# A selective-state-space layer and a Hadamard feed-forward layer: second LayerNorm by token halves, late weight rotation in three places, w_down tiles loaded first

**Profiler page.** One profiled execution on the slowest core, in us unless ns is written; L12 is line 12 of the kernel. 1 busy time (PEld: TensorE's weight loads), 2 busy tenths in 40 slices (PEclk: granted clock), 3 DMA queues, 4 the chain that ended last, 5 costly groups with the idle time before them and its releaser, 6 DMA issues. The chain is left out here.

```text
span 393.7 us, 5887 instructions; the slowest of 8 cores (384.8 to 393.7 us)
## 1 busy us (share of the span) xinstructions
PE 338.1 (86%) x2060; PEld 275.8 (70%) x2060; DVE 271.6 (69%) x461; ACT 198.9 (51%) x368; POOL 151.1 (38%) x203
## 2 busy tenths in 40 slices
PE   1468799999999999999769697966598699999994
PEld 1458677777777677788548694645473699999993
DVE  2468986899799967996996335999746445344324
ACT  2455465459533664367435467323345475566531
POOL 3256253213231213133646345762103067555640
PEclk9959899999999999998988699867599898999999
DMA  6990331050000370007000160000299536554201
GB/s 188 321 303 37 107 73 14 0 161 0 1 2 0 107 215 0 2 0 109 0 0 1 28 216 8 7 0 2 52 304 383 195 103 220 161 163 130 57 0 53
DMA packets 21444, 36.65 MB, mean 93 GB/s; under 512 B 4648, under 2 KB 6440, under 8 KB 20904
## 3 DMA queue, kind: packets, MB, share of 16 engines
q1 hardware_dynamic: 19016, 34.42, 27.8%
q0 software_dynamic: 2400, 1.87, 3.0%
HBM read 32.67 MB, written 4.92 MB: 95 GB/s over the span
## 5 line engine op out<-in xcount | busy, mean ns | idle before, releaser
L1060 PE MATMUL pj<-xt_hi,w_hi 128*128 128x256 f32 (+4 forms) x240 | 93.2, 388 | 15.0 <-ACT dt_heads L657 6.9
L1062 PE MATMUL pj<-xt_hi,w_lo 128*128 128x256 f32 (+4 forms) x240 | 84.5, 352 | 0.0
L1061 PE MATMUL pj<-xt_lo,w_hi 128*128 128x256 f32 (+4 forms) x240 | 84.3, 351 | 0.0
L1060 PEld LDWEIGHTS pj<-xt_hi,w_hi 128*128 128x128 f32 (+1 forms) x240 | 48.5, 202 | 24.3 <-issue 14.3
L619 ACT ACTIVATE raw<-pj 128x512 f32<-128x512 f32 (+1 forms) x46 | 23.5, 510 | 64.4 <-PE pj L1062 64.1
L1061 PEld LDWEIGHTS pj<-xt_lo,w_hi 128*128 128x128 f32 (+1 forms) x240 | 48.6, 203 | 8.3 <-issue 3.7
L1062 PEld LDWEIGHTS pj<-xt_hi,w_lo 128*128 128x128 f32 (+1 forms) x240 | 48.2, 201 | 5.8
L831 DVE SCALAR_TENSOR_TENSOR even_blocks<-raw,scan_vectors,even_blocks 128x256 f32<-128x256 f32 (+1 forms) x84 | 47.0, 623 | 0.2
L464 POOL COPY halo<-raw 128x3 f32<-128x3 f32 x46 | 14.0, 306 | 68.4 <-ACT odd_blocks L620 41.7
L831 DVE SCALAR_TENSOR_TENSOR odd_blocks<-raw,scan_vectors,odd_blocks 128x512 f32<-128x512 f32 x54 | 38.4, 774 | 0.1
L1653 PE MATMUL gu_ps<-xt_hi,gu_w_hi 128*128 128x256 f32 x128 | 36.7, 287 | 0.9 <-DVE xt_lo L1570 0.9
(11 more groups left out here) (232 smaller groups left out, 747.7 us busy)
## 6 DMA issues: line engine op xcount, KB each, us to landing
gu_w_raw<-in_w_gate SPq DMA_DIRECT2D x16, 256.0 KB, 3.8
gu_w_raw<-in_w_up SPq DMA_DIRECT2D x16, 256.0 KB, 4.0
dn_w_raw<-rotated_dram SPq DMA_DIRECT2D x16, 256.0 KB, 2.7
u_tiles<-in_u SPq DMA_DIRECT2D x3, 1024.0 KB, 10.7
odd_blocks<-in_w_in SPq DMA_DIRECT2D x10, 256.0 KB, 11.3
odd_blocks<-in_w_out SPq DMA_DIRECT2D x2, 1024.0 KB, 8.2
odd_blocks<-in_w_down SPq DMA_DIRECT2D x8, 256.0 KB, 7.9
rotated_dram<-odd_blocks SPq DMA_DIRECT2D x8, 256.0 KB, 2.9
```

The source lines that it names most:

```text
L1060: nc.tensor.matmul(dst, w_hi[:, n, k, 0:m], hi[:, k], start=(k == 0), stop=False)
L1061: nc.tensor.matmul(dst, w_hi[:, n, k, 0:m], lo[:, k], start=False, stop=False)
L1062: ins = nc.tensor.matmul(dst, w_lo[:, n, k, 0:m], hi[:, k], start=False, stop=(k == KD - 1))
```

**Starting point.**

| what | value |
|---|---|
| time, median of 3 runs | 392.61 us (390.74 to 392.77) |
| profiled execution, its own time | 395.51 us |
| span of its slowest core (core 4; the profile is of this core) | 393.7 us |
| spans of the eight cores | 384.8 to 393.7 us, granted TensorE clock 0.916 to 0.938 |
| TensorE matmul busy (PE) | 338.1 us (86%) |
| VectorE, ScalarE, GpSimd busy | 271.6, 198.9, 151.1 us |
| w_down tiles (`odd_blocks<-in_w_down`), issue to landing | 7.9 us median, 8 of 256 KB |
| rotated tiles stored (`rotated_dram<-odd_blocks`) | 2.9 us median, 8 of 256 KB |
| rotated tiles read back (`dn_w_raw<-rotated_dram`) | 2.7 us median, 16 of 256 KB |
| ScalarE's table load ahead of the first Silu (L1493) | 315.50 us, 1.28 us long |
| first Silu (L1493); end of its remainder on VectorE (L1582) | starts 317.61; 319.58 us |

**Task.**

```
x = x + mamba(layernorm(x))                 # 2048 tokens, width 512, inner width 1024
    # ... scan gives y and the gate z ...
    yg = y * silu(z)
    yn = yg * rsqrt(mean(yg * yg) + 1e-5) * norm_weight
    return yn @ out_proj_w.T
x = x + ffn(layernorm(x))
    x = fwht(x * SU_ug) / 64                # Walsh-Hadamard transform over 512
    up, gate = x @ W_up.T * ..., x @ W_gate.T * ...      # 512 -> 2048 each
    h = fwht(silu(gate) * up * SU_dp) / 64  # transform over 2048
    return h @ W_down.T * ...               # 2048 -> 512
```

**Patch.** The last four output tiles are computed for the first token half and then for the second, instead of both halves tile by tile; the gate's mean square is computed ahead of the first half's last tile. Each half then has its own residual sum, statistics, root and normalisation, in that order on VectorE, first half before second, and the addition of epsilon moves from GpSimd to VectorE. GpSimd begins its weight remainders after both halves are normalised. TensorE transposes the first half, does late products 0 to 3, transposes the second half, does products 4 to 6, then the input rotation, then product 7, whose result goes to the bank of the second half's output. ScalarE's copies of the late products stand in the corresponding places. SyncE issues the eight w_down loads ahead of all gate/up weight loads (two tiles of which came first before). The first gate/up block waits for seven late copies, the first down product for all eight.

```diff
--- before.py
+++ after.py
@@ -1361,6 +1361,9 @@
 
         D_AHEAD = 2
 
+        def late_bank(n):
+            return (gu_ps[0], gu_ps[1], dn_ps[0], dn_ps[1])[n % 2 + 2 * (n == LATE - 1)]
+
         def sign(i, k):
             return -1 if bin(i & k).count("1") % 2 else 1
 
@@ -1368,11 +1371,9 @@
         def _(sp):
             sp.dma_start(x1[:], a["u"][TOK0[NBK]:].rearrange("(t p) d -> p t d", p=P)).then_inc(residual_and_late_in, 16)
             wd, ro = (w.rearrange("(p b) c -> p b c", b=NI) for w in (w_down, rotd))
-            for e in range(2):
-                load_gu(sp, e)
             for n in range(LATE):
                 sp.dma_start(spare[:, n, :], wd[:, EARLY + n, :]).then_inc(residual_and_late_in, 16)
-            for e in range(2, GU_RAW):
+            for e in range(GU_RAW):
                 load_gu(sp, e)
             sp.wait_ge(residual_and_late_in, 16 * (1 + LATE))
             for n in range(LATE):
@@ -1422,10 +1423,10 @@
             pool.wait_ge(ms_done, 2)
             nc.gpsimd.tensor_tensor(g_rs[:], ms[:], neg_half[:], ALU.pow).then_inc(g_rs_done, 1)
 
-            pool.wait_ge(var_ready, OT)
-            nc.gpsimd.tensor_scalar(ve[:], mv[:, :, 1], EPS, None, ALU.add).then_inc(root_step, 1)
-            pool.wait_ge(root_step, 1)
-            nc.gpsimd.tensor_tensor(rs[:], ve[:], neg_half[:], ALU.pow).then_inc(rs_ready, 1)
+            for i in range(OT):
+                pool.wait_ge(root_step, i + 1)
+                nc.gpsimd.tensor_tensor(rs[:, i:i + 1], ve[:, i:i + 1], neg_half[:, i:i + 1], ALU.pow).then_inc(rs_ready, 1)
+            pool.wait_ge(xn_done, OT)
             for e in range(NI):
                 low_weights(e)
                 if e >= D_AHEAD:
@@ -1446,7 +1447,7 @@
             def high_down(n):
                 if n == 0:
 
-                    act.wait_ge(out_done, TI)
+                    act.wait_ge(out_done, TI - YR + OT)
                 act.wait_ge(dn_in[n % DN_RAW], 16 * (n // DN_RAW + 1))
                 if n >= DRING:
                     act.wait_ge(dn_done, n - DRING + 1)
@@ -1466,16 +1467,24 @@
             nc.scalar.activation(ms[:], n_ps[:, 0:OT], ACT.Copy, scale=1.0 / DI).then_inc(ms_done, 1)
             high_weights(0)
             high_weights(1)
-            for n in range(LATE):
+
+            def take_late(n):
                 act.wait_ge(late_ps, n + 1)
-                nc.scalar.activation(spare[:, n, :], gu_ps[n % 2][:], ACT.Copy).then_inc(late_done, 1)
+                nc.scalar.activation(spare[:, n, :], late_bank(n)[:], ACT.Copy).then_inc(late_done, 1)
+
+            for n in range(LATE - 4):
+                take_late(n)
             for k in range(KD):
                 act.wait_ge(xnt_ps, k // 2 + 1)
                 nc.scalar.activation(f_hi[:, k, :], xt_ps[k // 2][:, k % 2 * OWN:(k % 2 + 1) * OWN], ACT.Copy,
                                      scale=su_ug[:, k:k + 1]).then_inc(xt_hi_done, 1)
+            take_late(LATE - 4)
+            take_late(LATE - 3)
+            take_late(LATE - 2)
             for o in range(KD):
                 act.wait_ge(xh_ps, o + 1)
                 nc.scalar.activation(xh_hi[:, o, :], hr_ps[o % 2][:, 0:OWN], ACT.Copy).then_inc(xh_hi_done, 1)
+            take_late(LATE - 1)
             high_weights(2)
 
             def high_rotated(e):
@@ -1534,23 +1543,29 @@
                     nc.vector.tensor_scalar(s_gate, s_gate, float(DM) ** -0.5, None, ALU.mult).then_inc(consts_set, 1)
                     nc.vector.scalar_tensor_tensor(s_up, s_up, float(DM) ** -0.5, su_dp, ALU.mult, ALU.mult).then_inc(consts_set, 1)
                     chain.inc(nc.vector.tensor_scalar(wsc, wsc, float(INTER) ** -0.5, None, ALU.mult))
-            dve.wait_ge(out_done, TI)
             dve.wait_ge(g_rs_done, 1)
             dve.wait_ge(residual_and_late_in, 16 * (1 + LATE))
-            for i in range(OT):
+
+            def norm(i):
+                dve.wait_ge(out_done, TI - YR + 1 + i)
                 nc.vector.scalar_tensor_tensor(x1[:, i, :], o_ps[i][:], g_rs[:, i:i + 1], x1[:, i, :], ALU.mult, ALU.add)\
                     .then_inc(x1_done, 1)
-            for i in range(OT):
                 dve.wait_ge(x1_done, i + 1)
-                chain.inc(nc.vector.bn_stats(stats[:, i, :], x1[:, i, :]))
-            for i in range(OT):
-                chain.wait(dve, OT - 1 - i)
+                chain.link(dve, nc.vector.bn_stats(stats[:, i, :], x1[:, i, :]))
                 nc.vector.bn_aggr(mv[:, i, :], stats[:, i, :]).then_inc(var_ready, 1)
-            dve.wait_ge(rs_ready, 1)
-            dve.wait_ge(var_ready, OT)
-            for i in range(OT):
+                dve.wait_ge(var_ready, i + 1)
+                nc.vector.tensor_scalar(ve[:, i:i + 1], mv[:, i, 1:2], EPS, None, ALU.add).then_inc(root_step, 1)
+
+            def apply(i):
+                dve.wait_ge(rs_ready, i + 1)
+                dve.wait_ge(var_ready, i + 1)
                 nc.vector.tensor_scalar(xn[:, i, :], x1[:, i, :], mv[:, i, 0:1], rs[:, i:i + 1], ALU.subtract, ALU.mult)\
                     .then_inc(xn_done, 1)
+
+            norm(0)
+            apply(0)
+            norm(1)
+            apply(1)
 
             def low_rotated(e):
                 dve.wait_ge(r_hi_done, e + 1)
@@ -1594,38 +1609,53 @@
 
         @block.tensor
         def _(pe):
-            def out_tile(t):
+            def out_half(t, i):
                 wo_hi, wo_lo = (w[:, out_slot(t)].rearrange("p k m -> p (k m)") for w in (w_hi, w_lo))
                 pe.wait_ge(lo_done, t + 1)
-                for i in range(OT):
-                    tok = slice(i * P, (i + 1) * P)
-                    hi, lo = yg_hi[:, t % YR, tok], yg_lo[:, t % YR, tok]
-                    nc.tensor.matmul(o_ps[i][:], hi, wo_hi, start=(t == 0), stop=False)
-                    nc.tensor.matmul(o_ps[i][:], hi, wo_lo, start=False, stop=False)
-                    ins = nc.tensor.matmul(o_ps[i][:], lo, wo_hi, start=False, stop=(t == TI - 1))
-                ins.then_inc(out_done, 1)
-
-            for t in range(TI):
-                if t == TI - 1:
-
-                    pe.wait_ge(ones_set, 2)
-                    pe.wait_ge(sq_summed, TI)
-                    for i in range(OT):
-                        ins = nc.tensor.matmul(n_ps[:, i:i + 1], sqa[:, i * P:(i + 1) * P], ones[:], start=True, stop=True)
-                    ins.then_inc(norm_ps, 1)
-                out_tile(t)
-            pe.wait_ge(residual_and_late_in, 16 * (1 + LATE))
-            for n in range(LATE):
-                if n >= 2:
-                    pe.wait_ge(late_done, n - 1)
-                nc.tensor.matmul(gu_ps[n % 2][:], tile_had[:], spare[:, n, :], start=True, stop=True).then_inc(late_ps, 1)
-            pe.wait_ge(xn_done, OT)
-            for k in range(KD):
-                for i in range(OT):
+                tok = slice(i * P, (i + 1) * P)
+                hi, lo = yg_hi[:, t % YR, tok], yg_lo[:, t % YR, tok]
+                nc.tensor.matmul(o_ps[i][:], hi, wo_hi, start=(t == 0), stop=False)
+                nc.tensor.matmul(o_ps[i][:], hi, wo_lo, start=False, stop=False)
+                return nc.tensor.matmul(o_ps[i][:], lo, wo_hi, start=False, stop=(t == TI - 1))
+
+            def transpose_half(i):
+                pe.wait_ge(xn_done, i + 1)
+                for k in range(KD):
                     c0 = k % 2 * OWN + i * P
                     ins = nc.tensor.transpose(xt_ps[k // 2][:, c0:c0 + P], xn[:, i, k * P:(k + 1) * P], ident[:])
-                if k % 2:
-                    ins.then_inc(xnt_ps, 1)
+                    if i == OT - 1 and k % 2:
+                        ins.then_inc(xnt_ps, 1)
+
+            for t in range(TI - YR):
+                for i in range(OT):
+                    ins = out_half(t, i)
+                ins.then_inc(out_done, 1)
+            for i in range(OT):
+                for t in range(TI - YR, TI):
+                    if i == 0 and t == TI - 1:
+
+                        pe.wait_ge(ones_set, 2)
+                        pe.wait_ge(sq_summed, TI)
+                        for h in range(OT):
+                            ins = nc.tensor.matmul(n_ps[:, h:h + 1], sqa[:, h * P:(h + 1) * P], ones[:], start=True, stop=True)
+                        ins.then_inc(norm_ps, 1)
+                    ins = out_half(t, i)
+                ins.then_inc(out_done, 1)
+            transpose_half(0)
+            pe.wait_ge(residual_and_late_in, 16 * (1 + LATE))
+
+            def late_rotate(n):
+                if n == LATE - 1:
+                    pe.wait_ge(x1_done, OT)
+                elif n >= 2:
+                    pe.wait_ge(late_done, n - 1)
+                nc.tensor.matmul(late_bank(n)[:], tile_had[:], spare[:, n, :], start=True, stop=True).then_inc(late_ps, 1)
+
+            for n in range(LATE - 4):
+                late_rotate(n)
+            transpose_half(1)
+            for n in range(LATE - 4, LATE - 1):
+                late_rotate(n)
             pe.wait_ge(consts_set, 2)
```

(5 more changed lines are left out.)

**Effect.** Run time went up by 1.6%.

The changed kernel takes 399.08 us (median of 4 runs, 396.25 to 400.0) where the kernel before takes 392.69 us (390.74 to 392.9): ratio 1.0162, 95% interval 1.0101 to 1.0222, slower by 6.4 us. The profiled execution took 399.26 us, its slowest core (core 7) 397.4 us.

The account below looks back on a forecast made before the run. Two chains bound it: LayerNorm to input rotation, and the late tiles' stores before the first read-back. First transform 1.3 us later plus 0.7 us of half clock gave +2.0 us, 394.6 us, range 391.6 to 397.6.

Parts of the forecast that it names:

- The end of the input rotation: Second LayerNorm to input rotation: rotation starts 2.3 us earlier and its end moves from 313.5 to about 310.7 us.
- Store 2.8 us and load 2.7 us: Eighth late tile's trip through DRAM behind the input rotation: 2.8 plus 2.7 us, first transform at 321.6, 1.3 us lost.
- Half clock behind TensorE's gap: TensorE idle some 4 us after two gate/up blocks: clock fall costs up to 1.7 us, 0.7 counted.
- The sum: Whole kernel: the terms together make it 2.0 us slower, 394.6 us.
- The strongest other way: Rotation at full clock, store and load in 4.5 us: first transform 1.5 us earlier, 391 us; no chance of its own given.

Follow-up runs that it names:

- a second measurement: The changed kernel, unchanged, timed again: 397.26 us (6 runs) against 392.33 us of the kernel before, ratio 1.0111 (1.0067 to 1.0154).
- the two taken later: The kernel before, unchanged, profiled twice more: one execution each, 392.11 and 393.78 us.

**Why the direction was right and the size was not.**

The cause of the slowdown is the place of the eighth late product. Put behind the input rotation, its store ends last of the eight, the read-back of the first rotated w_down tile starts only when all eight are stored, and ScalarE's rounding of that tile stands ahead of the first Silu in an in-order engine. ScalarE waited 5.97 us for the tile, TensorE then stood empty for 5.5 us, and the clock behind that gap was 0.50 for 5.0 us. With this product alone put back the changed kernel took 391.18 us against 393.2 of the kernel before (ratio 0.9933, 0.9909 to 0.9957); with this product alone moved in the kernel before it took 403.59 us against 393.2 (ratio 1.0238, 1.0217 to 1.0259). The change lost 6.4 us (399.08 against 392.69), 4.9 us in a second measurement. The forecast was 394.6 us, 2.0 us slower, by the same mechanism. Two terms of its sum failed: the store, counted at 2.8 us, took 4.0, and the half clock behind TensorE's gap, counted at 0.7 us, cost 2.1. The terms follow, with the measured medians of eight cores, two profiles of either kernel (for the kernel before the two taken later).

- **The end of the input rotation, forecast 2.8 us earlier: right in total, by luck in its parts.** It ended 30.66 and 31.03 us into the second stage before and 27.50 and 28.54 after, 2.8 us earlier on average. The forecast had the LayerNorm start 3.4 us earlier, 1.1 us of that lost on the way to the rotation, and 0.5 us returned by the clock in it. With the loads of w_down ahead of the weights the LayerNorm started 2.8 us earlier (15.7 to 12.9), nothing was lost on the way (10.55 us from its start to the rotation's before, 10.54 after), and the clock returned nothing in the median: the rotation took 4.6 us after, and from median start to median end also 4.6 in the two later profiles of before (4.3 us on nine of their 16 cores, 5.5 to 5.8 on the other seven). The 5.6 us with 3.3 at half clock, from which the forecast worked, came from the one profile at hand, where seven of the eight cores took 5.5 us or more.
- **Store 2.8 us and load 2.7 us: the store was mis-sized.** The 2.8 us came from the last store of the kernel before, which was over well before the rotation's end. The store behind the rotation, the only one left to do, took 4.25 us from the end of its copy to the issue of the read-back on the profiled core, and 4.1 and 3.9 us between the medians of the cores (29.01 to 33.09, 30.04 to 33.89; 3.05 to 4.40 on single cores, 3.7 in their median); the load took the 2.7 us forecast. The trace shows what the forecast did not count: one of the store's sixteen shares started only when a fetch of 16 KB of instructions had ended (the packets are in the last section; no run took the fetch away). The other fifteen were through some 1.7 us after the copy on every core; without the late share the step would have taken about 2.2 us (an estimate: these 1.7 and the 0.5 us from the last packet to the read-back), less than forecast. With the product put back it took 2.1 to 2.2 us on every core. From the rotation's end to the first transform 10.9 us were forecast and 12.2 measured (6.8 before). The first transform so came 2.6 us later (37.6 to 40.2), not 1.3.
- **Half clock behind TensorE's gap, counted at 0.7 us: mis-sized, the largest miss in proportion.** At 0.50 the 5.0 us behind the gap cost 2.5 us on the profiled core; over the cores of both profiles these 5.0 us show 0.50 to 0.70 and the 55 us behind them 0.99 to 1.00. From the first transform to the last sum the kernel before needed 69.4 us in both later profiles and the changed kernel 71.7 and 71.4, so 2.1 us. The forecast named a fall that could cost 1.7 and then counted less than half of it, without a row that spoke for less. Where the eighth product went back, this stretch was 69.4 us again.
- **The sum.** The second stage grew by 4.7 us (107.0 to 111.7) instead of 2.0: 2.8 gained, 5.4 lost between rotation and first transform, 2.1 lost in the clock behind it. The measured times differ by 4.9 and 6.4 us. What the time of the slowest core grew by beyond these 4.7 us stays open. The stage is spread wider over the cores (109.5 to 115.4 us after, 105.9 to 109.7 before, again the later profiles), and it started 277.3 and 278.6 us into the span after, 277.4 and 276.0 before, but what makes some cores later was not isolated.
- **The profile that the forecast leaned on was not a usual execution.** It took 395.51 us where the timed runs took about 392.6, and from 324 to 338 us it ran at a granted clock of 0.81. It showed the stage before at 110.4 us, 3.4 us longer than the later profiles. The mismatch of 2.9 us between the profile and the median stood in the table of times and should have been traced to a stretch before the clock terms were priced.
- **The strongest other way, 391 us through a full clock in the rotation and a quicker trip, did not come.** The full clock came, but the rotation ended 2.8 us earlier and not the 4.3 that this way needed; and store and load took 6.8 and 6.6 us instead of 4.5. By its own terms this way brings the first transform 1.2 us forward, not the 1.5 that it states.

That the wait stands at the head of ScalarE's order, and not the trip as such, made most of the loss: with the product and its store left where the change put them and only the roundings of the first four rotated tiles moved later in ScalarE's order, the first two behind the second Silu, the time was 393.78 us, as before (ratio 0.9989, 0.9961 to 1.0018). In that arrangement TensorE still lost 1.5 us at the first down product, because the first tile, by then landed, was rounded late. The other parts of the change, the LayerNorm by halves, the late products in two places and the order of the loads, are together the gain of 0.67% that showed once the product was back; how it divides among them was not tried.

**What to carry to other kernels.**

Work that starts a trip through DRAM belongs as early as its data allow, even when a gap on the engine later in the order looks free for it: here 0.9 us of TensorE work, put into a gap of about that size (0.93 us in the profile of the kernel before), moved the last of eight stores behind the input rotation, and a store and a load of together some 6.7 us then stood ahead of the first Silu. Before moving a producer, list what every in-order engine has at its head when the consumer's data are late, because everything behind it waits too. And price an empty stretch of TensorE with the dense matmuls that follow it at half clock: some 5 us empty (4.4 to 5.6 over the cores) cost another 2.1 us here as a median.

**What the runs showed of the hardware that was not expected.**

One sixteenth of a store to DRAM came last by 2 us here, behind a fetch of instructions. The windows of the changed kernel (stretch, PE busy, granted clock, DMA share, GB/s; a packet is counted where it starts), the eighth tile's store of 256 KB being issued near 312.4, and one line on the DMA queues from 313.5 to 316.5 (packets, MB, share):

```profile
313.50:314.00 0.50, 0.50 (x6) 1.00 0.70 262
314.00:314.50 0.50, 0.50 (x6) 1.00 0.12 33
314.50:315.00 0.50, 0.50 (x6) 1.00 0.00 0
315.00:315.50 0.50, 0.50 (x7) 1.00 0.06 8
315.50:316.00 0.50, 0.50 (x7) 1.00 0.07 20
316.00:316.50 0.50, 0.50 (x7) 1.00 0.01 4
```

```profile
q8 instruction: 1, 0.02, 1.9%
```

The trace has the store as 128 packets of 2 KB, in sixteen shares that each end with a packet of 4 bytes. Fifteen shares have ended by 314.05. The last eight packets start one after another from 315.12 to 316.07, a share of 0.06, which is one of 16 DMA engines. The one packet of instructions (16 KB) runs from 314.21 to 315.13, and SyncE goes on at 316.64, 0.5 us behind the last packet. It is the same on all 32 cores of the four profiles in which the eighth product stands behind the input rotation: the last share starts within 0.02 us of the end of such a fetch. The records name no DMA engine; that the fetch and the share use the same one, and that the fetch holds the share up, is read from this coincidence. On the core shown the share is also late before the fetch's packet starts, for which the records give no cause, and in the kernel before single shares came late without a fetch, with steps of up to 4.86 us. The fetch is in every kernel. In the kernel before it starts 2.2 to 3.6 us behind the end of the rotation, the last copy having ended 6.8 us or more ahead of that end; in the changed kernel the copy ends 1.5 us behind it, and the store runs into the fetch. The median of the kernel's eight stores from issue to landing is 2.1 us, this one's 4.2.

The Trainium skill, "DMA: Bandwidth & Descriptors" (section "Anatomy of one DMA"), puts about 2.0 us of a DMA into a fixed part, for DMAs issued by GpSimd, most of it the confirmation that the last byte has landed, heaviest for DRAM. This trace agrees only in kind, for a store issued by SyncE: 0.8 us from the end of the copy to the first packet and 0.5 us from the last packet to the read-back's issue, 1.3 together.
